# Discarded identity products in four standing waits of a fused decoder kernel's attention stage

## The edit

A helper `warm(bank, n)` makes n products of the identity with the first half of the weight W_K into the first 256 columns of a PSUM bank. Nobody reads them; the bank is written again by the next work, with `start=True`. There are no semaphore updates on them. The helper is called in four places: ahead of the wait for `k_r` and `q_r` of each attention (one product, into `pW[0]`, behind a wait for the exponentials that read that tile), ahead of the wait for `cx_ok` in `middle` and in `last` (two products into `pW[0]`), and ahead of the wait for `ln1` in `middle` (four products for l = 0, two for l = 1, into `pT[l]`). The other engines' streams are the same.

```diff
@@ -922,6 +922,10 @@
+            def warm(bank, n):
+                for _ in range(n):
+                    pe.matmul(bank[:, 0:S], ident[:, :], dw[:, W_K, 0, :], start=True, stop=True)
+
             def residual(l, bank):
@@ -979,6 +983,8 @@
                 if i == 0 and a == 0 and l == 0:
                     pe.wait_ge(bias_ok, 5)
                 beside(0)
+                pe.wait_ge(ex.s, ex.at(i, max(number(l, a) - 2, -1)))
+                warm(pW[0], 1)
                 for c in range(C):
                     pe.wait_ge(k_r[c][l].s, k_r[c][l].at(i, a))
                     pe.wait_ge(q_r[c][l].s, q_r[c][l].at(i, a))
@@ -1078,6 +1084,7 @@
             def middle(i, l, n):
                 if n == 0:
+                    warm(pW[0], 2)
                     pe.wait_ge(cx_ok[l].s, cx_ok[l].at(i, 0))
                     turn(l, ao, tr_ao)
@@ -1087,6 +1094,7 @@
                 elif n == 6:
+                    warm(pT[l], (4, 2)[l])
                     pe.wait_ge(ln1[l].s, ln1[l].at(i, 0))
                     turn(l, x2, tr_x2)
```

## The computation

```python
x = _layernorm(x + attn(x, ...))                       # "gate": weights per token and channel, one projection
# cross-attention: keys and values from ctx, queries from x; positions are added
scores = einsum('bhqd,bhkd->bhqk', qh, kh) / sqrt(16)
ctx = einsum('bhqk,bhkd->bhqd', softmax(scores), vh)
x2 = _layer_norm(ctx @ Wo.T + q, ln1_g, ln1_b)
y = _layer_norm(relu(x2 @ W1.T + b1) @ W2.T + b2 + x2, ln2_g, ln2_b)
x = _layernorm(x + y)
# self-attention of the same shape, then a mixture of 8 experts (one per token)
x = _layernorm(x + mha(x))
out = _layernorm(x + moe(x))
```

## Baseline

| | us |
|---|---|
| median of 3 runs | 931.59 |
| the runs | 931.59, 934.66, 926.28 |
| the profiled execution | 925.8 |
| span of the profiled execution | 923.9 |
| mean granted TensorE clock (1 is full) | 0.847 |
| TensorE matmul busy | 695.4 (75%) |
| VectorE busy | 470.2 (51%) |
| ScalarE busy | 261.7 (28%) |

### Profiler output for the unedited kernel

The page is one execution under the profiler, slowest core; times in us unless marked ns, Lnnn a source line. Parts: engine busy times, 40 slices in busy tenths (PEclk is TensorE's granted clock), DMA queues, the critical chain, the costliest instruction groups (busy, mean ns, idle before and its releaser), DMA issues. The chain is left out here.

```text
span 923.9 us, 11767 instructions
## 1 busy us (share of the span) xinstructions
PE 695.4 (75%) x4012; PEld 443.1 (48%) x4012; DVE 470.2 (51%) x1248; ACT 261.7 (28%) x397; POOL 182.5 (20%) x211
## 2 busy tenths in 40 slices
PE   3961577979888797887887978879786700999993
PEld 3750444555555454555545555545453400565652
DVE  1884354555646456475474655745555270144443
ACT  1110122404244140433422314324042200234342
POOL 1001602102021010202112202011010015034445
PEclk9995778879898797989979799988796755899997
DMA  9590623052321214422305043210422088212210
GB/s 268 165 297 26 223 61 69 2 115 37 73 54 48 69 30 88 77 53 41 81 30 115 2 80 77 53 35 3 80 45 50 12 275 305 55 58 76 74 56 14
DMA packets 66014, 77.87 MB, mean 84 GB/s; under 512 B 10758, under 2 KB 53459, under 8 KB 65832
## 3 DMA queue, kind: packets, MB, share of 16 engines
q1 hardware_dynamic: 51576, 54.17, 23.5%
q10 hardware_dynamic: 10512, 10.62, 5.3%
q0 software_dynamic: 3872, 12.37, 4.2%
HBM read 32.76 MB, written 19.57 MB: 57 GB/s over the span
## 5 line engine op out<-in xcount | busy, mean ns | idle before, releaser
L1342 DVE TENSOR_REDUCE a_nmax<-wide 128x4 f32<-128x1024 f32 x128 | 151.5, 1216 | 75.0 <-PE wide L974 74.4
L1192 ACT ACTIVATE a_E<-wide 128x1024 f32<-128x1024 f32 x128 | 123.4, 1016 | 24.5 <-PE wide L974 24.1
L856 POOL TENSOR_TENSOR a_rstd<-a_var,nhalf 128x2 f32<-128x2 f32 x40 | 27.9, 698 | 513.9 <-DVE a_var L1307 513.9
L133 PE MATMUL bank<-a_th,dw 128*128 128x256 f32 x320 | 107.4, 482 | 10.1 <-DVE a_x L1317 6.6
L974 PE MATMUL wide<-a_K,a_Q 48*128 48x256 f32 x512 | 76.5, 400 | 32.7 <-DMA a_Q<-a_stage 21.5
L1165 ACT ACTIVATE a_th<-bank 128x512 f32<-128x512 f32 x48 | 28.7, 597 | 207.7 <-PE bank L921 207.7
L133 PE MATMUL bank<-dw,a_th 128*128 128x256 f32 x320 | 87.1, 406 | 0.0
L133 PEld LDWEIGHTS bank<-a_th,dw 128*128 128x128 f32 x320 | 69.3, 233 | 35.7 <-issue 15.2
L974 PEld LDWEIGHTS wide<-a_K,a_Q 48*128 48x128 f32 x512 | 49.8, 247 | 73.9 <-issue 46.4
L974 PE MATMUL wide<-a_Q,a_K 50*128 50x256 f32 x512 | 62.9, 337 | 19.6 <-ACT a_E L1192 10.8
L133 PEld LDWEIGHTS bank<-dw,a_th 128*128 128x128 f32 x320 | 62.4, 205 | 27.4 <-ACT a_th L1165 10.1
(11 more groups left out here) (256 smaller groups left out, 977.8 us busy)
## 6 DMA issues: line engine op xcount, KB each, us to landing
a_K<-a_stage SPq DMA_DIRECT2D x64, 128.0 KB, 3.5
a_Q<-a_stage SPq DMA_DIRECT2D x64, 128.0 KB, 5.3
xs_d<-g_blank POOLq DMA_DIRECT2D x1, 5911.0 KB, 28.5
m_xs<-xs_d SPq DMA_DIRECT2D x23, 257.0 KB, 2.7
w<-in_w_dram SPq DMA_DIRECT2D x1, 4096.0 KB
a_K<-a_stage ACTq DMA_DIRECT2D x32, 128.0 KB, 3.0
a_Q<-a_stage ACTq DMA_DIRECT2D x32, 128.0 KB, 4.8
x_d<-a_x SPq DMA_DIRECT2D x16, 256.0 KB, 4.8
```

The source lines that it names most:

```text
L133: last = pe.matmul(out, left[c], right[c], start=(start and c == 0), stop=(stop and c == n - 1))
L856: pool.tensor_tensor(rstd[l][:, :], var[l][:, :], nhalf[:, 0:T], ALU.pow).then_inc(rs_ok[l].s, 1)
L1192: act.activation(Ex[g % 2][:, kt, :, :], pW[r % 2][:, :].rearrange("p (h s) -> p h s", h=4), ACT.Exp, scale=HD ** -0.5).then_inc(ex.s, 1)
L1342: dve.tensor_reduce(nmax[l][:, t, :].rearrange("p (h c q e) -> p h q c e", h=HALVES, c=C, q=2)[:, jj // 2, jj % 2, :, :], pW[r % 2][:, :]. ...
```

## Measured

The kernel now needs 3.4% less time.

The changed kernel takes 899.99 us, median of 4 runs (892.94 to 903.28), against 931.97 us of the kernel before, 4 runs beside it (926.28 to 934.66). The ratio is 0.9655, 95% interval 0.9579 to 0.973: faster by 3.5%. In a later comparison the same kernel gave 903.74 us, 6 runs, ratio 0.97 (0.9652 to 0.9748). The profiled execution of after took 903.28 us, with a span of 901.4 us against 923.9 us.

The account below looks back on a forecast made before the run. Bound: TensorE falling behind at half clock in attention, with VectorE waiting. Four fifths of 34 us is 27, less 0.5 late starts, 26.5; 931.6 gives 905, said as 904 us for narrower spread; range 888 to 921 us.

Parts of the forecast that it names:

- The bound: Attention stage: 159.9 us at half clock, 14 of 17 stretches behind waits the change fills; cost paid where VectorE waits.
- The cost: All sites: 36 us of added work at full clock, hidden in the waits except 0.5 us of late starts in all.
- The price at half clock: Added products: 1.03 us each at half clock, 74 us in all, outlasting waits by 0.8 to 1.6 us per site.
- The sum: Attention stage: 34 us gained if all 14 falls go, from middles, heads behind a context wait and two first lasts.
- price of a fall in a middle: Eight middles: VectorE's waits of 2.08 and 1.30 us for scores, with early falls, cost 27.8 us in all.
- share of four fifths: All falls: 27 us of the possible 34 us won, since some falls come in rounds paced by VectorE.
- The lasts: Two first lasts give 2 us; two context waits in a last give 0.5 us each.
- The heads behind the context: Turn to end of W_O: 1.6 us each, twice in a middle, 3.2 us; two in a last, 0.5 us each.
- VectorE's two waits: Sign in the middles: the waits of 2.08 and 1.30 us for scores are gone from most middles.
- The falls move: Rival: clock falls later, in a middle's first pass; half the middles keep their waits, gain 13 us, 919 us; chance 0.13.
- Nothing happens: Rival: identity products do not count for the clock, or these waits are not the cause; 931 us; chance 0.09.
- Slower: Rival: clock stays low, products outlast waits, turns behind `cx_ok` and `ln1` start late; half the sites 12 us, 944 us; chance 0.06.

Follow-up runs that it names:

- thin products: The changed kernel with all 72 added products using 32 rows of the identity in place of 128, same count and places: 927.72 us, ratio 0.9935.
- a later kernel: Kernel with products between rounds and in `first`, plus seven ahead of the very first attention and one or two behind the last attention's later rounds: 884.98 us.
- the kernel with a product between the rounds: The changed kernel plus one product behind the third round of each middle's first pass and two ahead of W_K in `first`: 883.39 us, ratio 0.9508.

## Afterwards

### Why the prediction was right, point by point

**The bound.** That the falls are a cause, and that half clock is paid where VectorE waits for PE, was shown: thin products of the same count and length gave 927.72 us, full ones 899.99 and 903.74, and the kernel whose clock read 1.00 from 130 to 650 us gave 883.39 us. VectorE's wait for scores went from 74.4 to 56.9 us, 17.5 of the 22.5 us by which the span shrank.

**The cost.** All its terms held at full clock: 1.03 us for two products, 1.99 for four, 0.39 us of wait left behind each, and in the middles shown the turns still start behind VectorE and not behind PE's own queue. The one site that was feared to be late, two products in a second middle against 0.84 us of wait, still shows 0.41 us idle at its turn in pair 1: the round ahead of it came 4.54 us behind the turn of `a_ao`, in place of 5.17 us, so that the wait had become longer. The price at half clock, 1.03 us, was paid in the trace of after by one product ahead of the very first attention alone, and otherwise in the last attention of a later kernel, at 1.1 us.

**The buy.** The sum was right in total, 26.5 us forecast for the profiled execution's time, from 925.8 us, and 22.5 us found, or 32.0 and 24.7 us by the medians of the two comparisons. How it came about was not as forecast. Its price of a fall in a middle was good: with no half clock from 130 to 650 us, in the kernel with a product between the rounds, the eight middles take 29.9 us less than before, against 27.8 and 3.2 us in the sum. Its share of four fifths was not: in the two traces of the change the middles give 15.3 and 11.8 us, half of that or less. The forecast's own reason for some falls to stay ("only the turn and rounds paced by VectorE follow, so some falls will come there") held for five of the eight middles in after, and for six in the later execution. What made up for it was counted low or at nothing. The lasts give 3.9 and 4.5 us, where the sum had 3 us with every fall gone; they give 14.0 us in the kernel just named. The very last attention, whose fall the sum set aside, and the time up to the end of the first attention give another 3.2 and 4.6 us. That the total fell so close is in part luck. The heads behind the context were counted at 3.2 us and more; with those sites alone nothing was gained that can be told from none, since the fall then came at the next wait. So a site's gain has to be counted with the wait that follows it.

**The signs.** Half-clock time was to be under 70 us and was 86.9 us, and 93.5 us in the later execution: 37.1 us of the 86.9 lie in the second middles. VectorE's two waits were to be gone from most middles, and both are gone from three of eight in after and two of eight later. Both signs point to falls that moved, though the time was right. The stretch left at the end of the stage (680.60) and the turns behind VectorE came as forecast. The spread of the runs was to narrow and did not: 10.3 us in the first comparison and 6.6 us in the second, against 8.4 us before.

**The rivals.** "The falls move" is what happened in five and six of the eight middles of the two traces. Its price for them, half of 27.8 us, was about right, but its time of 919 us was not, because the other attentions gained as said above. "Nothing happens" falls with the thin and the full products. "Slower" did not occur; twice as many products showed its mechanism, lateness behind PE's own queue, and lost 9.6 to 13.3 us against the change.

**The Trainium skill.** Here the clock fell behind waits of 1.25 to 2.50 us, and in the middles behind one of 0.77 us between rounds that came a few microseconds later, and with products in these waits half-clock time went from 159.9 to 86.9 us. The Trainium skill, in "TensorE: Matmul & The Clock Gate", section "Why this matters for your kernels", ties a drop in mid-kernel to an idle gap longer than any of these. The traces differ from it, and the measurement decides: by that rule the time would have been 931.6 us.

**Open.** Why one execution falls at a place where another with the same rows does not; what the product ahead of the first rounds would bring alone; and the 0.65% of the thin products.

### What to carry to other kernels

Where the granted clock reads half within a dense stage, look ahead of each such stretch for the wait of the engine, then at who waits for TensorE behind it: the cost is read at the waiting engine, not from the length of the stretch. Discarded products are free only in a wait that is longer than they are, and they have to lie ahead of the fall. Count a site together with the waits behind it, since a clock held at one can be lost at the next. Waits of 0.77 and 1.34 us count too: filling those two sorts brought 16.6 us on top. And take several executions before a gain is put down to a site.

### What the runs showed of the hardware

- A full float32 product of the identity with 256 columns takes 0.50 us in a row of four (1.99 us), and one with 32 rows of 128 the same (1.99 us); the first held the clock in places where the second did not.
- The clock fell within dense work too: in a first middle of the change's later execution it fell at about 159.2 us, 3.5 us behind the wait for the norm, when W_1 products had begun (158.92), with only one wait of 0.77 us between.
- The same instructions with waits equal to 0.01 us kept the clock in one execution and lost it in another, and a lost clock cost a first middle 2.3 to 4.0 us (36.63 against 38.90 to 40.60 us in one execution). That is a spread of several microseconds between executions of one kernel, as in 892.94 to 903.28 us.
